# Ternary and 8-bit weight preparation shared with GpSimd, and a router normalised on ScalarE with its batches chosen in groups of 2, 3, 5 and 6

**Trace summary.** One profiled execution on the slowest core, in us unless ns is written; L12 is line 12 of the kernel. 1 busy time (PEld: TensorE's weight loads), 2 busy tenths in 40 slices (PEclk: granted clock), 3 DMA queues, 4 the chain that ended last, 5 costly groups with the idle time before them and its releaser, 6 DMA issues. The chain is left out here.

```text
span 3018.7 us, 51190 instructions
## 1 busy us (share of the span) xinstructions
PE 2572.1 (85%) x19346; PEld 1815.5 (60%) x19362; DVE 1726.8 (57%) x3923; ACT 1330.5 (44%) x2672; POOL 942.0 (31%) x764
## 2 busy tenths in 40 slices
PE   5999949789679999999999846489997439999998
PEld 3676626567554555555555435356664428888887
DVE  5777758749455656666665559678785412222222
ACT  3676668626742434343434358546664101111111
POOL 4677620003101122112212202456664542222222
PEclk8999979999789999999999979889998569999999
DMA  8676510200010000000000000276762423333332
GB/s 193 125 148 125 104 42 1 63 1 1 6 65 8 5 8 5 8 5 8 5 8 2 1 32 1 50 152 135 144 132 56 153 64 68 69 68 71 71 69 32
DMA packets 154902, 173.88 MB, mean 58 GB/s; under 512 B 24352, under 2 KB 134208, under 8 KB 154688
## 3 DMA queue, kind: packets, MB, share of 16 engines
q1 hardware_dynamic: 129408, 136.72, 20.5%
q0 software_dynamic: 14496, 20.36, 3.7%
q10 hardware_dynamic: 10784, 13.90, 1.5%
HBM read 120.70 MB, written 49.71 MB: 56 GB/s over the span
## 5 line engine op out<-in xcount | busy, mean ns | idle before, releaser
L239 POOL TENSOR_TENSOR L2x_halves_sum<-L2x_probs 128x512 f32<-128x512 f32 x128 | 162.8, 1271 | 799.1 <-ACT L2x_probs L254 799.1
L1344 PE MATMUL L3f_pH<-L3f_xgT,L3f_W 128*128 128x256 f32 x1184 | 265.5, 382 | 9.0 <-ACT L3f_hT L1373 8.2
L1352 PE MATMUL L3f_pY<-L3f_W,L3f_hT 128*128 128x256 f32 x1184 | 261.7, 379 | 0.0
L338 DVE TENSOR_REDUCE L2x_mx<-L2x_pS 128x2 f32<-128x512 f32 x256 | 165.1, 687 | 163.1 <-PE L2x_pS L468 163.0
L1344 PEld LDWEIGHTS L3f_pH<-L3f_xgT,L3f_W 128*128 128x128 f32 x1184 | 225.9, 191 | 42.6 <-ACT L3f_hT L1373 10.6
L1373 ACT ACTIVATE L3f_hT<-L3f_pH,L3f_b 128x256 f32<-128x256 f32 x148 | 69.5, 474 | 411.3 <-PE L3f_pH L1344 347.9
L1352 PEld LDWEIGHTS L3f_pY<-L3f_W,L3f_hT 128*128 128x128 f32 x1184 | 222.1, 190 | 28.7
L2819 DVE TENSOR_REDUCE L0x_mx<-L0x_pS 128x2 f32<-128x512 f32 x256 | 164.5, 685 | 76.2 <-PE L0x_pS L2945 74.2
L2819 DVE TENSOR_REDUCE L3x_mx<-L3x_pS 128x2 f32<-128x512 f32 x256 | 164.7, 687 | 70.8 <-PE L3x_pS L2945 68.2
L2592 POOL TENSOR_TENSOR L3x_halves<-L3x_probs 128x512 f32<-128x512 f32 x128 | 162.7, 1273 | 115.5 <-ACT L3x_probs L2648 114.6
L2592 POOL TENSOR_TENSOR L0x_halves<-L0x_probs 128x512 f32<-128x512 f32 x128 | 162.7, 1273 | 110.2 <-ACT L0x_probs L2648 107.8
(11 more groups left out here) (557 smaller groups left out, 6044.7 us busy)
## 6 DMA issues: line engine op xcount, KB each, us to landing
L0x_k_stack<-L0x_k_parts_dram SPq DMA_DIRECT2D x112, 128.0 KB, 7.4
L3x_k_stack<-L3x_k_parts_dram SPq DMA_DIRECT2D x112, 128.0 KB, 7.6
L0x_q_stack<-L0x_q_parts_dram SPq DMA_DIRECT2D x32, 384.0 KB, 5.6
L3x_q_stack<-L3x_q_parts_dram SPq DMA_DIRECT2D x32, 384.0 KB, 5.7
L3f_W<-in_L3f_W ACTq DMA_DIRECT2D x12, 1024.0 KB
L3f_xg<-tokens_by_expert SPq DMA_DIRECT2D x38, 260.0 KB
L0x_q_parts_dram<-L0x_q_parts SPq DMA_DIRECT2D x16, 384.0 KB, 2.9
L0x_k_parts_dram<-L0x_k_parts SPq DMA_DIRECT2D x16, 384.0 KB, 3.8
```

Source lines behind the costliest of these rows:

```text
L239: nc.gpsimd.tensor_tensor(halves_sum[n % 2][:, :, :], probs[n % 2][:, :, 0, :], probs[n % 2][:, :, 1, :], ALU.add).then_inc(halved, 1)
L338: nc.vector.tensor_reduce(mx[:, :, 2 * p + u], pS[u][:, :].rearrange("p (j s) -> p j s", j=TB), AX.X, ALU.max).then_inc(max_done, 1)
L1344: ins = nc.tensor.matmul(pH[c % 4][:, 0:TILE], W1[par][:, kc, c * P:(c + 1) * P], xgT[:, kc, :], start=kc == 0, stop=kc == KC - 1)
L1352: ins = nc.tensor.matmul(pY[j][:, 0:D], hT[:, c, j * P:(j + 1) * P], W2[par][:, c, :], start=c == 0, stop=c == HCH - 1)
```

**Starting point.**

| what | us |
|---|---|
| median of 3 runs | 3015.89 |
| lowest and highest run | 3008.74, 3039.82 |
| the profiled execution, its own time | 3020.84 |
| the profiled execution, its span | 3018.7 |

**Computes.**

```python
# ternary feed-forward (layer L0f, w_gate and w_up 1024x256, w_down 256x1024)
def _act_quant(x):
    scale = 127.0 / clip(max(abs(x), axis=-1), 1e-5); return clip(round(x * scale), -128, 127) / scale
def _weight_quant(w):
    scale = 1.0 / clip(mean(abs(w)), 1e-5);           return clip(round(w * scale), -1, 1) / scale
h = silu(bitlinear(x, w_gate)) * bitlinear(x, w_up);  out = bitlinear(h, w_down)

# 8-bit feed-forward (layer L2f, 704 inner columns)
x_scale = sigmoid(clip_factor) * max(abs(x)) / 127     # one scale for the whole of x
w_scale = max(abs(w), axis=1) / 127                     # one scale for each row of w

# routed experts (layer L3f, 8 experts, 1024 inner columns)
gate_scores = softmax(x @ Wg + bg)
topk_scores, topk_idx = top_k(gate_scores, 2)           # every token goes to two experts
out = sum(sel * softmax(topk_scores))
```

**Change tried.**

**Ternary layer.** GpSimd gets a program: it normalises tiles 16 to 31 and writes `xr` for all 32 tiles. ScalarE keeps tiles 0 to 15 and the rounding of the weights. VectorE sums the weights first and takes only the first two row maxima before the scale; the clip and the cast to `wint` become two passes on VectorE, and the last two maxima, with the scales of tiles 16 to 31, come behind them.

**8-bit layer.** ScalarE applies the sigmoid behind the normalisation instead of ahead of it. GpSimd does the rounding to `wr`. VectorE handles matrix i before quarter i of x.

**Router.** GpSimd does the memsets. VectorE normalises batch 0 only, ScalarE the others, through a new `shift`, behind the copies of `xT`. The groups are 2, 3, 5 and 6. TensorE does the logits of batch 1 ahead of the transposes of batch 2. `over_experts` moves on ScalarE to the last batch of its own group. The padding of expert 0 is scattered in the first block, ahead of the last tile.

```diff
-    GROUPS = (2, 4, 4, 6)
+    GROUPS = (2, 3, 5, 6)
@@ routed_experts, scalar
+                    def normalize(b):
+                        for j in range(TB):
+                            t = TB * b + j
+                            ins = nc.scalar.activation(XN[:, t, 0:D], X[:, t, :], ACT.Identity, bias=shift[:, t:t + 1],
+                                                       scale=core.rstd[:, t:t + 1])
+                        ins.then_inc(xn_ready, 1)
+                    act.wait_ge(shift_ready, 1)
+                    normalize(1)
...
+                        if b + 2 < B:
+                            normalize(b + 2)
                         i = group_of[b]
+                        if b == first_of[i] + GROUPS[i] - 1:
+                            over_experts(i)
                         if i and b == first_of[i] + 1:
-                            over_experts(i - 1)
                             over_chosen(i - 1)
@@ routed_experts, vector
+                    nc.vector.scalar_tensor_tensor(shift[:, :], core.mean[:, :], -1.0, core.rstd[:, :], ALU.mult, ALU.mult)\
+                      .then_inc(shift_ready, 1)
                     normalize(0)
-                    normalize(1)
-                    nc.vector.memset(ones[:, :], 1.0)
...
-                    for b in range(2, B):
-                        normalize(b)
...
+                    for i in range(len(GROUPS)):
+                        choose(i)
+                        place(i)
@@ routed_experts, tensor
+                        last_of_first = b + 1 == GROUPS[0]
+                        if last_of_first:
+                            logits(b)
                         if b + 1 < B:
                             transposes(b + 1)
-                        logits(b)
+                        if not last_of_first:
+                            logits(b)
@@ routed_experts, gpsimd
+                            if t == NT - 2:
+                                pool.wait_ge(pads_ready, 1)
+                                for j in range(TB):
+                                    pool.indirect_dma_start(gathered, bass.IndirectOffsetOnAxis(ap=pad_slot[:, 0, j:j + 1],
+                                                                                                axis=0),
+                                                            pad_rows[:, j, :], None).then_inc(added, 16)
@@ ternary_ffn, gpsimd
+                pool.wait_ge(shift_ready, 1)
+                for t in range(NT // 2, NT):
+                    ins = nc.gpsimd.tensor_scalar(XN[:, t, :], X[:, t, :], core.mean[:, t:t + 1], core.rstd[:, t:t + 1],
+                                                  ALU.subtract, ALU.mult)
+                    if t % GT == GT - 1:
+                        ins.then_inc(late_xn_ready, 1)
+                for t in range(NT):
+                    if t == 0:
+                        pool.wait_ge(late_xn_ready, 2)
+                    pool.wait_ge(qs_ready, 1 if t < NT // 2 else 2)
+                    if t >= 2:
+                        pool.wait_ge(aT_full, t - 1)
+                    nc.gpsimd.tensor_scalar(xr[t % 2][:, :], XN[:, t, :], qs[:, t:t + 1], ROUND, ALU.mult, ALU.add)\
+                      .then_inc(xr_ready, 1)
@@ ternary_ffn, scalar
-                for t in range(NT):
+                for t in range(NT // 2):
...
-                    if i:
-                        act.wait_ge(w_clipped, i)
-                        nc.scalar.activation(wint[i - 1][:, :], w32[i - 1][:, :], ACT.Copy, bias=-ROUND).then_inc(w_ready, 1)
-                scale_x(0)
-                scale_x(1)
-                take_aT(0)
+                    if i == 1:
+                        take_aT(0)
@@ ternary_ffn, vector
-                    nc.vector.tensor_scalar(w32[i][:, :], w32[i][:, :], ROUND + 1.0, ROUND - 1.0, ALU.min, ALU.max)\
-                      .then_inc(w_clipped, 1)
+                    nc.vector.tensor_scalar(wint[i][:, :], w32[i][:, :], ROUND, 1.0, ALU.subtract, ALU.min).then_inc(w_clipped, 1)
+                    dve.wait_ge(w_clipped, i + 1)
+                    nc.vector.tensor_scalar(wint[i][:, :], wint[i][:, :], -1.0, None, ALU.max).then_inc(w_ready, 1)
+                largest(2)
+                largest(3)
+                input_steps(1)
+                dve.wait_ge(qs_ready, 2)
+                input_scales(1)
@@ int8_ffn, scalar: the two lines move behind the four groups of xt
-                    act.wait_ge(clip_in, 32)
-                    nc.scalar.activation(clip[:, :], clip[:, :], ACT.Sigmoid).then_inc(sig_ready, 1)
...
+                    act.wait_ge(clip_in, 32)
+                    nc.scalar.activation(clip[:, :], clip[:, :], ACT.Sigmoid).then_inc(sig_ready, 1)
@@ int8_ffn, gpsimd
+                    for i in range(3):
+                        pool.wait_ge(winv_ready, i + 1)
+                        for c in range(rows_of[i]):
+                            ins = nc.gpsimd.tensor_scalar(wr[i][:, c, :], w32[i][:, c, :], winv[i][:, c:c + 1], ROUND,
+                                                          ALU.mult, ALU.add)
+                        ins.then_inc(wr_ready, 1)
@@ int8_ffn, vector
                     for i in range(3):
+                        round_weights(i)
                         largest(i)
-                        round_weights(i)
```

More of the change, by code:

```diff
@@ L996, in routed_experts @@
             g, p8, hot1, hot2, both, pos = (sb1(s, [P, NT, E]) for s in ("g", "p8", "hot1", "hot2", "both", "pos"))
-            top, total, p1, p2 = (sb1(s, [P, NT]) for s in ("top", "total", "p1", "p2"))
+            top, total, p1, p2, shift = (sb1(s, [P, NT]) for s in ("top", "total", "p1", "p2", "shift"))
             per, cum, cex = (sb1(s, [P, E, NT]) for s in ("per", "cum", "cex"))
@@ L1235, in _ @@
                 def _(pool):
+                    nc.gpsimd.memset(ones[:, :], 1.0)
+                    nc.gpsimd.memset(pad_rows[:, :, :], 0.0)
+                    nc.gpsimd.memset(one_row[:, :], 1.0)
+                    for nb in sorted(set(GROUPS)):
+                        nc.gpsimd.memset(keep[nb][:, :, :], 1.0)
+                    nc.gpsimd.memset(top[:, :], 0.0).then_inc(ones_ready, 1)
                     for i, nb in enumerate(GROUPS):
@@ L1475, in _ @@
                              dram["L0f_wd"].rearrange("(c p) n -> p c n", p=P)).then_inc(w_in[2], 16)
+            @block.gpsimd
+            def _(pool):
+                pool.wait_ge(shift_ready, 1)
[12 more added lines that the diff above has]
+                      .then_inc(xr_ready, 1)
             @block.scalar
             def _(act):
-                def scale_x(t):
-                    act.wait_ge(qs_ready, 1)
-                    if t >= 2:
-                        act.wait_ge(aT_full, t - 1)
-                    nc.scalar.activation(xr[t % 2][:, :], XN[:, t, :], ACT.Copy, bias=ROUND, scale=qs[:, t:t + 1])\
-                      .then_inc(xr_ready, 1)
                 def take_aT(t):
@@ L1556, in largest, with input_steps, input_scales @@
                 def largest(g):
-                    dve.wait_ge(xn_ready, g + 1)
-                    return nc.vector.tensor_reduce(amax[:, GT * g:GT * (g + 1)], XN[:, GT * g:GT * (g + 1), :], AX.X, ALU.max,
-                                                   apply_absolute_value=True)
-                largest(0)
+                    if g < 2:
+                        dve.wait_ge(xn_ready, g + 1)
+                    else:
+                        dve.wait_ge(late_xn_ready, g - 1)
+                    then_wait(nc.vector.tensor_reduce(amax[:, GT * g:GT * (g + 1)], XN[:, GT * g:GT * (g + 1), :], AX.X, ALU.max,
+                                                      apply_absolute_value=True))
+                def input_steps(half):
+                    ts = slice(half * NT // 2, (half + 1) * NT // 2)
+                    then_wait(nc.vector.tensor_scalar(step_x[:, ts], amax[:, ts], 1e-5, 1.0 / 127.0, ALU.max, ALU.mult))
+                    nc.vector.reciprocal(qs[:, ts], step_x[:, ts]).then_inc(qs_ready, 1)
+                def input_scales(half):
+                    ts = slice(half * NT // 2, (half + 1) * NT // 2)
+                    nc.vector.tensor_scalar(dqg[:, ts], step_x[:, ts], wmean[:, 0:1], None, ALU.mult)
+                    then_wait(nc.vector.tensor_scalar(dqu[:, ts], step_x[:, ts], wmean[:, 1:2], None, ALU.mult))
                 for i in range(3):
@@ L1566, in _ @@
                         ins.then_inc(sums_taken, 1)
-                    then_wait(largest(i + 1))
-                then_wait(nc.vector.tensor_scalar(step_x[:, :], amax[:, :], 1e-5, 1.0 / 127.0, ALU.max, ALU.mult))
-                nc.vector.reciprocal(qs[:, :], step_x[:, :]).then_inc(qs_ready, 1)
+                    else:
+                        largest(i)
+                input_steps(0)
                 dve.wait_ge(sums_ready, 1)
```

53 lines of the change are left out of this document (18 added, 35 removed).

**Estimate beforehand.** Layers run one after another, so each edit gains what it takes off the start of the loop behind it; GpSimd's queue bounds the router. 7.4 + 5.7 + 24.1 = 37.2 us off 3015.9 gives 2978.7, range 2967 to 2993.

**Effect.** The edit saved 0.9% of the run time.

The changed kernel's median is 2988.27 us (13 runs, 2981.01 to 3006.21); beside it the kernel before took 3018.08 (13 runs, 3008.74 to 3039.82). The medians lie 29.8 us apart. The ratio of the two kernels' times is 0.991, with a 95% interval of 0.9893 to 0.9926: some 27 us less, 22 to 32 by the interval, with one per cent (30.2 us) inside it. The forecast was 37.2 us less. The profiled execution took 2981.01 us, its span is 2979.2.

A forecast was written before the change was run, and what follows sets the result against it.

The forecast's parts named there:

- rival (b): Ternary and 8-bit layers: GpSimd's tensor_scalar costs 1.27 us, leaving 27.2 us of gain, 2988.7; chance 6 in 100.
- 7.4 forecast: Ternary layer: first `h` 8.4 us earlier, less 1 us for the first tiles; 7.4 us gained, bounds 1.5 to 9.
- one price p = 0.64: GpSimd's tensor_scalar on 128x256, without a row of its own, taken as half the 512-column add: 0.64 us.
- The rival that priced this, p = 1.27: GpSimd's tensor_scalar as dear as the 512-column add: ternary layer loses 4.6 us; chance 6 in 100.
- the 1 us that I had taken off: Ternary loop: 1 us deducted for the first tiles, whose matmuls no longer follow each other; bounds 0 and 2.
- 5.7 forecast: 8-bit layer: copies of transposed weights start 5.7 us earlier, the chain behind them unchanged; bounds 0.3 to 6.5.
- The dear-GpSimd rival: GpSimd's tensor_scalar at 1.27 us: 8-bit layer loses 5.4 us, ternary 4.6; chance 6 in 100.
- 24.1 forecast: Router: scatters start 5.0 us earlier and run without pause, first load 27.1 earlier; less 3 is 24.1 us.
- the allowance that wasn't needed: Router: 3 us deducted for possible pauses of the scatter queue, bounds 0 and 10.
- (a): Router: VectorE becomes the bound, slots come after the queue is empty; router 17.1 us, total 2985.7; chance 16 in 100.
- (c): Ternary and 8-bit: GpSimd needs over 2.1 us for 128x256, costing 39 us together; chance 4 in 100.
- (d): The moves do nothing because a DMA is late, first weights landing 8 us later; chance 2 in 100.

The follow-up runs named there:

- e8: The changed kernel unaltered, profiled and timed again: median 2988.01 us, ratio to the kernel before 0.9891.
- e10: The changed kernel, but in the router VectorE normalises all 32 tiles in the order of before: router 132.5 us, timed once without a ratio.
- e1: The kernel before, unchanged, profiled and timed a second time: ratio 1.0011 to itself, router 128.3 us.
- e7: The changed kernel with ScalarE normalising 24 ternary tiles, GpSimd the last 8, and the third quarter's maximum ahead of the clips: median 2988.00 us, ratio to before 0.9891.
- e3: The kernel before with only the ternary layer's part of the change: ratio to before 0.9983.
- e4: The kernel before with only the 8-bit layer's part of the change: ratio to before 0.9992.
- e9: The kernel before with only the router's groups changed, to 2, 3, 5, 6 batches: router 133.7 us, timed once without a ratio.

**Why the prediction was right or wrong.**

It forecast 37.2 us and a time of 2978.7; measured are 2988.27 and some 27 us. The time lies in the range of 2967 to 2993, but the likeliest case was too large. The chance of 0.74 for more than one per cent is left open: 0.991 is on the wrong side of the line, 0.9891 for the same kernel in e8 on the right one, and both intervals hold 0.99. That the range held is in part luck. The router's 16 us lie outside its own bounds of 17.1 to 27.1; the range was wide enough for that because rivals with other mechanisms had stretched it. That rival (b) with its 2988.7 is nearly the measured median is chance too. And one of its own signs of being wrong came true: a tensor_scalar of GpSimd over 1.0 us.

**Ternary, 7.4 forecast, 2.2 measured.** Right: the weights' sums first, rounding 17.3 us after the DMA (17.25), the second clip pass at 0.7 (0.69 alone), and that the loop gains nothing. Wrong: one price p = 0.64 for two instructions of different form. `xr` takes 0.48, the normalisation 1.21, with 1.34 from one to the next. The rival that priced this, p = 1.27, charged the layer 4.6 us; 4.51 is what ScalarE then stood idle (5.45 in e8). The first `h` came 3.65 us earlier in that profile instead of 8.4 (2.7 in e8 and e10: 36.25 from the first statistic, against 38.98). From first to last `h` it is then 131.1 to 132.3 us, against 130.5 to 130.9: about the 1 us that I had taken off.

**8-bit, 5.7 forecast, 6.4 to 6.7 measured.** Each step came as worked out: `wg` copies 20.1 us after the block's first DMA, at 1758.38 (20 forecast), GpSimd hidden, since its form there is the cheap one. The other 0.6 us came behind the first copies. The dear-GpSimd rival would have charged this layer 5.4: it was right for one layer and wrong for the other.

**Router, 24.1 forecast, 16 measured.** Every step about the changed kernel held: first scatter 5.3 us earlier (5.0; 4.8 in e8), no pause, 66 scatters at 1.27, and 10.1 us from the last scatter's start to the load (9.95). What failed is the other side of the subtraction. The 139.2 us of the profile before held 10.9 us that only that execution had, and e1 shows 128.3. The prediction did see 3 us of pauses whose releaser is not shown, and took them out of its estimate for after; it didn't take them, or what was extra in the 9.63, out of before. An effect without a releaser, in one profile, was counted as the kernel's. Then the whole 37.2 was subtracted from the median of the runs, 3015.9, which lay 5 us below the execution that it had been read from.

**The sum.** 37.2, less 10.9 for the router's baseline, less 5.2 for the ternary layer, plus 3 for the allowance that wasn't needed and 1.0 for the 8-bit layer, is 25.1; the stages show 24.9. The rivals: slots too late for the queue (a) did not come true, although its size, 17.1, is close to the 16 measured, for another reason; (b) held in one of two layers; (c) and (d) did not.

**VectorE beside GpSimd.** The Trainium skill, SBUF — State Buffer, "SBUF: two separate sides", has GpSimd and VectorE's two-port forms take turns on one port pair, an instruction at a time. The trace agrees in sign, but the delays are smaller than one of GpSimd's instructions of 1.21 us: while GpSimd normalises, VectorE's `step_x` takes 0.60 us and its two clip passes 1.45 and 0.92; in e7, where GpSimd is done by then, 0.17, 1.23 and 0.69. The sum went without it, and here it cost nothing that can be seen: rounding started as forecast, and the third rounding waited for `aT` anyway.

**What to carry to other kernels.**

Before subtracting a stage of a profile, look for idle time that has no releaser, and take the same stage from a second profile: the largest term of this sum, 24.1 us, was half as large again as the 16 measured, because of one execution. The second profile also says how much of such an idle stretch is extra, here 6.0 and 1.6 us of 9.63 and 9.65. Price each form of a GpSimd instruction by itself, and write `(x - m) * r` as `x * r + s` with `s = -m * r` there, which took 0.55 us instead of 1.21. And a change of the grouping that costs 5.4 us alone and gives 2.0 beside another edit can only be judged in the pair.

**What was not expected of the hardware.**

- GpSimd's tensor_scalar on 128x256: 404 to 550 ns as multiply and add, 934 as a multiplication alone, 1154 to 1218 with a subtraction first.
- In one execution VectorE started 6.0 us after the count that it waited for had ended, and the trace shows no releaser; with the same router e1, e3, e4 and e9 show no such delay there.
- The length of L1x, which no edit touches, goes with the granted clock in its second 10 us: 200.1 to 200.3 us at 1.00, 202.6 to 203.5 at 0.80 to 0.83.
- The attention layer L3x, which no edit touches, takes 381.0 to 401.7 us from one execution to the next. TensorE's waits there for two DMAs, `k_stack` and `q_stack`, go with it. The kernel with 401.7 (e10), and below it e8 with 381.3:

```profile
PE L3x_pS L2991 <- DMA L3x_k_stack<-L3x_k_parts_dram: 30.4, 14, 10.9
PE L3x_pT L3005 <- DMA L3x_q_stack<-L3x_m_lo: 11.4, 5, 5.3
```

```profile
PE L3x_pS L2990 <- DMA L3x_k_stack<-L3x_k_parts_dram: 27.6, 12, 10.7
PE L3x_pT L3004 <- DMA L3x_q_stack<-L3x_m_lo: 2.9, 3, 1.3
```

(columns: total, times, longest; us). 41.8 us of waits against 30.5 are 11.3 of the 20.4 us between them; the rest I can't place. This spread, as large as most of the effects here, is why the stages had to be read one by one.
